# Shorter lags between the stages of a tile: the matrix stages 0, 1, 1 and 2 rounds behind the transposes, the sums 9, and a shorter drain

### Which function is being tuned?

```python
e = item_emb[uv_adjacency]              # 4096 x 64 rows of 128
r = rating_emb[ratings]
p = user_emb[nodes]
x = relu(concat([e, r]) @ w1 + b1)
x = relu(x @ w2 + b2)
a = relu(concat([x, broadcast(p)]) @ wa1 + ba1)
a = relu(a @ wa2 + ba2)
logits = (a @ wa3 + ba3)[..., 0]
return einsum('nk,nkd->nd', softmax(logits), x)
```

### What was edited?

The lags of L1, L2, A1, A2 become 0, 1, 1, 2, of the softmax 6, of the broadcast 8, of the sum 9. L1 of a tile now follows its own transposes in one round, with L2 of the tile before (and, in one round of four, the logits) between. TensorE's order becomes transposes, L2, logits, L1, A2, A1, broadcast. The orders on ScalarE and VectorE are rearranged to match; the softmax's shift goes to the end of VectorE's round. After the last transposes there are 7 rounds in place of 12, with two broadcasts and two sums in most of them, in two PSUM banks from tile 9 of the last group on (`ps_t` is free by then).

```diff
-LAG_L1, LAG_L2, LAG_A1, LAG_A2 = 1, 2, 3, 4
-LOGIT_DELAY = 2 * QT
+LAG_L1, LAG_L2, LAG_A1, LAG_A2 = 0, 1, 1, 2
+LAG_A1_HI = LAG_A1 + 1
+LOGIT_DELAY = QT + LAG_A2
 LAG_BC = LOGIT_DELAY + 2
 LAG_SUM = LAG_BC + 1
...
+DRAIN_BC = {0: (8, 9), 1: (10, 11), 4: (12, 13), 5: (14, 15)}
+DRAIN_SUM = {0: (7,), 1: (8, 9), 2: (10, 11), 4: (12, 13), 5: (14, 15)}
+DRAIN_TWO_BANKS = 9
...
+        def bc_bank(tile):
+
+            second = isinstance(tile, int) and tile >= TILES - GT + DRAIN_TWO_BANKS and tile % 2
+            return ps_t if second else ps_bc
...
 # VectorE, a round: e, a1_lo, weighted + sum, expo_w, x1_lo, den, shift of the logits
+                    if live(g, r, LAG_A1_HI):
+                        dve.wait_ge(s_a1_hi, done(g, r, LAG_A1_HI))
...
+                    if not drain(g) and r % QT == H_MAX and softmax_live(g, r):
+                        shift_logits(softmaxes(g, r))
...
 # TensorE, a round
-                        if live(g, r, 1):
-                            pe.wait_ge(s_e, done(g, r, 1))
                         for c in range(CPT):
...
+                    if live(g, r, LAG_L2):
+                        k = (r - LAG_L2) % 2
                         pe.wait_ge(s_x1_lo, done(g, r, LAG_L2))
+                        product(ps_l2[:], w2_hi[:], w2_lo[:], x1_hi[:, k, :], x1_lo[:, k, :]
+                                ).then_inc(s_l2, 1)
...
+                    if live(g, r, LAG_L1):
+                        t = (r - LAG_L1) % GT
+                        if t % QT == 0:
+                            pe.wait_ge(s_onehot, g * GQ + ((r - LAG_L1) // QT + 1))
+                        pe.wait_ge(s_e, done(g, r, LAG_L1))
+                        nc.tensor.matmul(ps_l1[:], w1_f[:, 0, :], e[:, t % 2, :],
+                                         start=True, stop=False)
...
-            groups(pe, group, R_OUT + 1)
+            groups(pe, group, DRAIN_OUT + 1)
```

More of the change, by code:

```diff
@@ L59 @@
 R_PT, R_PCOPY, R_PW, R_PX = 12, 12, 13, 14
[L60 to L64, removed]
+R_USER0, R_USER1 = 15, 6
+R_ONEHOTS = (1, 5, 9, 14)
+R_DEN_W, R_DEN_T, R_RDEN, R_OUT = 3, 5, 6, LAG_SUM
+H_MAX = LOGIT_DELAY % QT
+H_EXP = H_MAX + 1
+DRAIN_BC = {0: (8, 9), 1: (10, 11), 4: (12, 13), 5: (14, 15)}
+DRAIN_SUM = {0: (7,), 1: (8, 9), 2: (10, 11), 4: (12, 13), 5: (14, 15)}
+DRAIN_TWO_BANKS = 9
+DRAIN_DEN_T, DRAIN_RDEN, DRAIN_OUT = 4, 5, 6
 USER_ROWS = 32
@@ L239, in softmax_live, with drain, tiles_at, tile_in_group @@
             return not isinstance(g, int) or 0 < softmaxes(g, r) <= TILES // QT
+        def drain(g):
+            return isinstance(g, int) and g == GROUPS
+        def tiles_at(g, r, lag, drained):
+            if drain(g):
+                return [TILES - GT + t for t in drained.get(r, ())]
+            return [g * GT + (r - lag)] if live(g, r, lag) else []
+        def tile_in_group(g, r, tile, lag):
+            return tile % GT if drain(g) else (r - lag) % GT
+        def bc_bank(tile):
+            second = isinstance(tile, int) and tile >= TILES - GT + DRAIN_TWO_BANKS and tile % 2
+            return ps_t if second else ps_bc
+        def rounds_of(g):
+            if drain(g):
+                return DRAIN_DEN_T, DRAIN_RDEN, DRAIN_OUT
+            return R_DEN_T, R_RDEN, R_OUT
         def has_x(g):
@@ L393, in group @@
                     load_items(0)
-            groups(sp, group, R_OUT + 1)
+            groups(sp, group, DRAIN_OUT + 1)
             sp.wait_ge(s_out, 16 * GROUPS)
@@ L476, in group @@
                 for r in range(rounds):
-                    items = has_x(g) and X_FIRST <= r and X_SP + X_ROUND * (r - X_FIRST) < P
-                    if items and (r - X_FIRST) % X_ROUNDS_PER_LOAD == 0:
-                        part = load_item_offsets(r)
+                    if live(g, r, LAG_A1_HI):
+                        act.wait_ge(s_a1, done(g, r, LAG_A1_HI))
+                        nc.scalar.activation(a1_hi[:, (r - LAG_A1_HI) % 2, :], ps_a1[:], ACT.Relu
+                                             ).then_inc(s_a1_hi, 1)
+                    if part is not None:
+                        load_items(part, r - 1, 3)
+                    part = None
+                    if has_x(g) and X_FIRST <= r and X_SP + X_ROUND * (r - X_FIRST) < P:
+                        part = load_item_offsets(r)
+                    if live(g, r, LAG_L2):
+                        act.wait_ge(s_l2, done(g, r, LAG_L2))
+                        nc.scalar.activation(x2[:, (r - LAG_L2) % X2_SLOTS, :], ps_l2[:],
+                                             ACT.Relu, bias=b2_col[:, 0:1]).then_inc(s_x2, 1)
+                    if part is not None:
+                        load_items(part, r, 0)
                     if r % QT == H_EXP and softmax_live(g, r):
@@ L487, in group @@
                                              ).then_inc(s_x1_hi, 1)
[L488 to L494, removed]
-                        load_items(part, r, 1)
[L496 to L501, removed]
+                    if part is not None:
+                        load_items(part, r, 1)
                     if r == X_FIRST - 1 and has_x(g):
@@ L507, in group @@
                                              bias=ba2_col[:, 0:1]).then_inc(s_a2f, 1)
-                    if items:
-                        load_items(part, r, 3)
+                    if part is not None:
+                        load_items(part, r, 2)
                     if r in R_ONEHOTS:
@@ L518, in group @@
                         copy_user()
-                    if r == R_OUT and group_live(g, 1):
+                    if r == rounds_of(g)[2] and group_live(g, 1):
                         act.wait_ge(s_out_t, g)
@@ L525, in group @@
                                              scale=rden[:, 0:1]).then_inc(s_out_c, 1)
-            groups(act, group, R_OUT + 1)
+            groups(act, group, DRAIN_OUT + 1)
         @block.vector
@@ L609, in _, with by_edge, shift_logits, sums @@
             user_join(0, 1)
+            def by_edge(t):
+                return t[:].rearrange("p (n k) -> p n k", k=DEG)
+            def shift_logits(count):
+                dve.wait_ge(s_lg, count)
+                nc.vector.reduce_max(mx[:], by_edge(ps_lg), axis=AX.X).then_inc(s_max, 1)
+                dve.wait_ge(s_max, count)
+                nc.vector.tensor_scalar(mxb[:], mx[:], ba3_all[:, 0:1], None, ALU.add
+                                        ).then_inc(s_maxb, 1)
+                dve.wait_ge(s_maxb, count)
+                nc.vector.scalar_tensor_tensor(
+                    by_edge(shifted), by_edge(ps_lg), ba3_all[:, 0:1],
+                    mxb[:].rearrange("p (n a) -> p n a", a=1).broadcast_to([P, NPT, DEG]),
+                    ALU.add, ALU.subtract).then_inc(s_sub, 1)
+            def sums(g, r):
+                for tile in tiles_at(g, r, LAG_SUM, DRAIN_SUM):
+                    dve.wait_ge(s_bc, tile + 1)
+                    if not isinstance(tile, int) or tile > 0:
+                        dve.wait_ge(s_sum, tile)
+                    t = tile_in_group(g, r, tile, LAG_SUM)
+                    nc.vector.tensor_tensor(weighted[:], bc_bank(tile)[:], x2[:, t % X2_SLOTS, :],
+                                            ALU.mult).then_inc(s_mul, 1)
+                    dve.wait_ge(s_mul, tile + 1)
+                    if t == 0 and group_live(g, 1):
+                        dve.wait_ge(s_out_t, g)
+                    nc.vector.reduce_sum(
+                        out_T[:, NPT * t:NPT * t + NPT],
+                        weighted[:].rearrange("p (n k) -> p n k", k=DEG), axis=AX.X
+                    ).then_inc(s_sum, 1)
             def group(g, rounds):
@@ L616, in group @@
                         nc.vector.tensor_copy(e[:, r % 2, :], ps_t[:]).then_inc(s_e, 1)
[L617 to L622, removed]
+                    if live(g, r, LAG_A1_HI):
+                        dve.wait_ge(s_a1_hi, done(g, r, LAG_A1_HI))
+                        k = (r - LAG_A1_HI) % 2
+                        nc.vector.scalar_tensor_tensor(a1_lo[:, k, :], ps_a1[:], 0.0,
+                                                       a1_hi[:, k, :], ALU.max, ALU.subtract
+                                                       ).then_inc(s_a1_lo, 1)
+                    if drain(g) and r % QT == H_MAX and softmax_live(g, r):
+                        shift_logits(softmaxes(g, r))
+                    if not drain(g):
+                        sums(g, r)
                     if r % QT == H_EXP and softmax_live(g, r):
@@ L626, in group @@
                         nc.vector.scalar_tensor_tensor(
-                            expo_w[:, r // QT % 2, :], ps_lg[:], cst[:, C_LO + 2:C_LO + 3],
-                            expo_hi[:], ALU.mult, ALU.subtract).then_inc(s_expo_w, 1)
+                            expo_w[:, (r - LOGIT_DELAY) % GT // QT % 2, :], ps_lg[:],
+                            cst[:, C_LO + 2:C_LO + 3], expo_hi[:], ALU.mult, ALU.subtract
+                        ).then_inc(s_expo_w, 1)
                     if live(g, r, LAG_L1):
```

(64 more changed lines are left out.)

### What does the profiler show before the change?

One profiled execution on the slowest core, in us unless ns is written; L12 is line 12 of the kernel. 1 busy time (PEld: TensorE's weight loads), 2 busy tenths in 40 slices (PEclk: granted clock), 3 DMA queues, 4 the chain that ended last, 5 costly groups with the idle time before them and its releaser, 6 DMA issues. The chain is left out here.

```text
span 2564.6 us, 50942 instructions
## 1 busy us (share of the span) xinstructions
PE 2424.6 (95%) x9987; PEld 1499.7 (58%) x9987; DVE 2034.6 (79%) x3507; ACT 1606.8 (63%) x2658; POOL 1906.9 (74%) x2022
## 2 busy tenths in 40 slices
PE   5999999999999999999999999999999999999997
PEld 3656565555655655656566566566555565565654
DVE  4878788787887878878788778788877788787887
ACT  3656666666666666666666666666666666666664
POOL 7777777777777777777777777777777777777772
PEclk9999999999999999999999999999999999999998
DMA  3222222222222222222222222222222222222220
GB/s 97 61 61 62 62 57 62 62 61 60 61 59 61 62 60 62 57 61 62 62 61 59 60 61 61 61 60 58 62 62 61 61 57 62 62 61 60 61 57 24
DMA packets 116933, 155.55 MB, mean 61 GB/s; under 512 B 65831, under 2 KB 79086, under 8 KB 116494
## 3 DMA queue, kind: packets, MB, share of 16 engines
q0 software_dynamic: 64576, 132.38, 20.7%
q1 hardware_dynamic: 46094, 18.96, 4.2%
q10 hardware_dynamic: 5952, 1.54, 0.3%
HBM read 150.60 MB, written 2.10 MB: 60 GB/s over the span
## 5 line engine op out<-in xcount | busy, mean ns | idle before, releaser
L402 POOL DMA_INDIRECT gathered<-in_item_emb,idx x2017 | 1905.6, 945 | 615.5 <-issue 606.9
L790 PE MATMUL ps_l<-e,w_f 128*128 128x512 f32 x1024 | 540.8, 610 | 12.6 <-DVE x_lo L632 11.4
L647 DVE SCALAR_TENSOR_TENSOR a_lo<-ps_a,a_hi 128x512 fp32r<-128x512 f32 x512 | 351.0, 686 | 249.4 <-ACT a_hi L498 247.5
L822 PE MATMUL ps_a<-x,wa_f 128*128 128x512 f32 x1024 | 523.5, 592 | 2.1 <-DVE a_lo L647 2.1
L486 ACT ACTIVATE x_hi<-ps_l 128x512 fp32r<-128x512 f32 x512 | 303.2, 592 | 350.5 <-PE ps_l L792 318.0
L632 DVE SCALAR_TENSOR_TENSOR x_lo<-ps_l,x_hi 128x512 fp32r<-128x512 f32 x512 | 350.5, 684 | 160.9 <-ACT x_hi L486 160.7
L492 ACT ACTIVATE x<-ps_l,b_col 128x512 f32<-128x512 f32 x512 | 350.8, 685 | 198.3 <-PE ps_l L716 173.1
L616 DVE COPY e<-ps_t 128x512 f32<-128x512 f32 x512 | 348.6, 681 | 82.7 <-PE ps_t L773 80.7
L792 PE MATMUL ps_l<-onehot,rating_st 128*128 128x512 f32 x512 | 412.4, 806 | 0.0
L824 PE MATMUL ps_a<-ind,user_st 128*128 128x512 f32 x512 | 407.4, 796 | 0.0
L773 PE MATMUL ps_t<-cst,gathered 128*128 128x128 f32 x2017 | 313.5, 278 | 87.4 <-DMA gathered<-in_item_emb,idx 83.7
(11 more groups left out here) (68 smaller groups left out, 2783.3 us busy)
## 6 DMA issues: line engine op xcount, KB each, us to landing
user_rows<-in_user_emb SPq DMA_DIRECT2D x3968, 0.5 KB
gathered_x<-in_item_emb ACTq DMA_DIRECT2D x2976, 0.5 KB
gathered<-in_item_emb,idx POOLq DMA_INDIRECT x2017
gathered_x<-in_item_emb SPq DMA_DIRECT2D x992, 0.5 KB
rate_raw<-in_ratings SPq DMA_DIRECT2D x128, 80.0 KB
idx<-in_edge_idx SPq DMA_DIRECT2D x128, 8.0 KB
x<-in_node_of_edge SPq DMA_DIRECT2D x1, 2048.0 KB, 14.1
out_rows_dram<-out_rows SPq DMA_DIRECT2D x32, 64.0 KB
```

What stands on the lines that cost most here:

```text
L402: return nc.gpsimd.indirect_dma_start(out=dst, out_offset=None, in_=table, in_offset=bass.IndirectOffsetOnAxis(ap=index, axis=0))
L647: nc.vector.scalar_tensor_tensor(a1_lo[:, k, :], ps_a1[:], 0.0, a1_hi[:, k, :], ALU.max, ALU.subtract).then_inc(s_a1_lo, 1)
L790: nc.tensor.matmul(ps_l1[:], w1_f[:, 0, :], e[:, t % 2, :], start=True, stop=False)
L822: nc.tensor.matmul(ps_a1[:], wa1_f[:, 0, :], x2[:, t, :], start=True, stop=False)
```

### How long did it take before?

| what | value |
|---|---|
| median of three runs | 2566.31 us (2565.89 to 2566.48) |
| the profiled execution: its time, its span | 2566.47 us, 2564.6 us |
| busy: PE, PE weight loads, DVE, ACT, POOL | 95%, 58%, 79%, 63%, 74% |
| first and last start of a chunk's transpose | 28.7 us, 2527.8 us |
| starts of five tiles' transposes, early | 62.87, 66.88, 72.01, 76.25, 81.80 us |
| PE idle, released by a gather's DMA | 83.7 us in 79 waits |
| PE idle before L1, released by `x1_lo` | 11.4 us in 41 waits |

### What was expected?

The prediction took TensorE, with L1 waiting for its own tile's copy, to set the pace at 19.75 us per four rounds, just above GpSimd's gathers. From 28.7 us, 128 such steps and 26 us of drain gave 2576 us, range 2551 to 2615.

### What happened to the run time?

Change in run time: +3.5%.

The changed kernel takes 2656.58 us (median of five runs, 2652.22 to 2657.55) against 2566.48 us: a ratio of 1.035, interval 1.0335 to 1.0359. It is 90 us slower.

The account below looks back on a forecast made before the run.

Parts of the forecast that it names:

- GpSimd's gathers set the pace before: GpSimd issues a gather every 1.25 us without a break; 63 gathers a group make 19.7 us per four rounds.
- The empty time before L1: On TensorE, waiting for the tile's own copy: some 0.25 us empty plus 0.1 us slower matmul, 0.35 us in three rounds of four.
- The logits were to cover it in their round: On TensorE, the fourth round of four: the logits fill the wait for the copy, so no 0.35 us is charged there.
- VectorE late by 0.4 us after the shift: In the round after the softmax's shift, VectorE comes to the copy about 0.4 us late; less where that hides.
- The sum per four rounds: TensorE's loop time: 18.9 - 0.6 + 0.2 + 1.05 + 0.4 = 19.95 us, taken as 19.75 us.
- its 0.2 us: Added to TensorE's time per four rounds for a broadcast that the early rounds lacked in part.
- The base of that sum: Four early TensorE rounds of the kernel before: 18.9 us, less 0.6 us of waiting, plus 0.2 us for a broadcast.
- the forecast's own terms: Added to TensorE's four early rounds: 1.05 us for the wait before L1 and 0.4 us for VectorE's late copy.
- break-even of 19.65: The loop time in us per four rounds at which the changed kernel would equal the one before; a small error decides.
- slower was named as the likelier side: Whole kernel: slower by over 0.2% got 0.50, faster by over 0.2% 0.38, within 0.2% 0.12.
- The drain: From the last transposes to the end: 37 us before, estimated 26 us after, 11 us less.
- The strongest way to the other side: Gaps stay below 19.6 us per four rounds, GpSimd still sets the pace: 2554 us; faster by over 0.2% got 0.38.

### Why was the prediction wrong in its size?

The main cause: L1 now waits, in nearly every round, for VectorE's copy of that same round's transposes. With that one dependence taken out (L1 fed with the copy of the tile before, the old wait for that copy back ahead of the transposes, everything else as changed) the kernel took 2560.5 us, against 2656.6 with it and 2567.3 before. The wait costs in two ways. In a plain round TensorE stands still for the end of the copy: 4.60 us against 4.24. In the round after the logits VectorE reaches the copy late, behind the softmax's shift, and L1, `x1_hi`, `x1_lo`, shift, copy and the next L1 close a loop of 5.02 us.

Point by point:

- That GpSimd's gathers set the pace before, and that a wait before L1 would take it over: right. GpSimd's wait for TensorE rose from 8.6 to 103.7 us.
- The empty time before L1, forecast at 0.35 us a plain round: measured 0.36. With 0.23 us of the broadcast put into it, these rounds fell to 4.37 us. The logits were to cover it in their round, and did: 5.44 us against 5.43 before.
- VectorE late by 0.4 us after the shift: measured 5.02 against 4.60. It was named as a late arrival that might hide; it is a loop, and it did not hide. The broadcast put into the empty time left those rounds at 5.03 and 5.09 us; the shift issued ahead of `x1_lo` brought them to 4.60 and 4.62, and the kernel to 2596.9 us.
- The sum per four rounds, forecast at 19.75 us: this is the step that failed. Without the work that comes once a group, two plain rounds, one with logits and one after the shift make 2 x 4.60 + 5.44 + 5.02 = 19.66 us. The measured mean is 20.36 (a quarter of 81.44 us). The missing 0.70 is that once-a-group work, 2.8 us a group, for which the sum had no term; its 0.2 us stood for a broadcast. Before, the gathers' pace covered this work: TensorE still had 83.7 us of waiting for them. With every copy on TensorE's path it adds up, in a group's rounds counted from 0: 0.90 us in round 15 (VectorE's split of the users' product, ahead of the shift), 0.76 in round 0, 0.42 in round 13 (the users' product on TensorE), 0.32 in round 7 (two short steps of VectorE ahead of the shift) and 0.4 in the others. With the users' work moved one round earlier, round 15 fell by 0.89 us and the kernel came to 2622.1 us. 0.61 us times 128 steps is 78 us, nearly the whole distance from 2576 to 2656.6.
- The base of that sum, four early rounds of the kernel before without their wait, put at 18.9 - 0.6 + 0.2 = 18.5 us: 0.4 us too high. The round with the wait took 5.13 us against 4.24 for the next one, so the wait cost 0.89 us and not 0.6, and 0.11 us were transposes of the users' rows, done once a group. Rounds without either make 3 x 4.23 + 5.43 = 18.12 us. With this base the forecast's own terms come to 18.12 + 1.05 + 0.4 = 19.57 us, just under its break-even of 19.65. So that slower was named as the likelier side was in part luck: it rested on this error, and not on the work that made the loss.
- The drain: from the last transposes to the end 28.6 us, forecast 26, before 37.1. It saves 8.5 us, not 11; in the kernel whose L1 doesn't wait, that was the net gain but for 2 us.
- The strongest way to the other side, gathers still setting the pace and 2554 us: it needed less than 19.6 us of TensorE per four rounds, and the change took 20.36. Only with the wait before L1 taken out did the gathers set the pace again, at 2560.5 us.

What stays open: of the once-a-group work only the split's 0.9 us was moved by a run. The other shares are differences of round lengths, and their causes were read from the trace.

### What carries over to other kernels?

A lag between stages is slack, and work that is done once in a while is paid out of it. Before a lag is cut to zero, add up the longest round of every engine on the new loop, with its occasional work, and not the average round: here the rounds without such work came out even (19.66 us against the gathers' 19.68 us per four), and the occasional work made the loss. What stands in a queue between a wait and the work that releases the next wait should be only what that loop needs: putting the softmax's shift ahead of `x1_lo` was worth 60 us, and the users' work one round earlier 34 us, by their place alone.

### What did the runs show of the hardware?

- ScalarE stands idle for some 2 us each time its loop turns. In the changed kernel its first instruction of a group had idle time ahead of it with no releaser that the profile shows, for example

```profile
1413.14 0.60 ACT L511 ACTIVATE a_hi<-ps_a 128x512 fp32r<-128x512 f32 x1 [2.18 <-issue]
```

  and the waits list 59.4 us of this in 27 cases, 26 of them (1.9 to 2.5 us each) at the loop's 26 turns. Round 0 takes 5.0 to 5.6 us there and 4.75 to 4.86 in the groups that aren't behind a turn. With longer lags it went unseen: before, round 0 took 5.42 to 5.44 us in every group from the second on. In the trace, ScalarE's next instruction comes 2.4 to 3.0 us after the branch that ends a pass, and SyncE's 2.4 to 2.9 us after; on VectorE and GpSimd it is 0.04 and 0.12 us at most at these turns. In each of these gaps on ScalarE and SyncE, and in none on the other two, the DMA queue that the page calls `instruction` moves a packet of 8192 bytes, whose end comes 1.0 to 1.3 us before the engine goes on. That points to the loading of the loop's instructions as the cause; no run varied it.
- VectorE's next instruction starts before the record of the last one ends: in the changed kernel's timeline the copy, `a1_lo` and the product start at 1325.87, 1326.46 and 1327.06, 0.60 us apart, with records of 0.68 us; the reduction that waits for the product's result follows after 0.72 (1327.78). The Trainium skill (VectorE: DVE Perf Modes, The DRAIN you can't avoid) speaks of a gap from start to start and of a next op that, when not held, starts earlier; the trace agrees, with 0.60 us under records of 0.68. So VectorE's records overstate what its queue needs where nothing waits, while a loop through it pays the whole record: L1 started 0.73 us after the copy did (1304.74 to 1305.47).
